# A last group with an order of its own, ScalarE reciprocal deviations, and unread products on TensorE

## The diff under test

The group-wise hooks are replaced, for the last group only, by one written order. The power function of GpSimd is replaced, in all groups, by a logarithm and an exponential on ScalarE. The copy of B and C leaves `softplus` and becomes a step of its own, and the six high copies of a stack become four and two. `unread` steps are new: PE multiplies `ident` by `bout_bc` into `ps_kq`, which nobody reads then; 15 such products of 128x192 in all, at six places of the last group.

```diff
--- before.py
+++ after.py
...
@@ -43,6 +44,7 @@
 GROUP_PAIRS = (8, 8, 8, 8)
 CLASS_AT = 4
 SECOND_HALF = (0, 1, 1)
+HIGH_COPIES = ((0, 0), (0, 1), (1, 0), (1, 1), (0, 2), (1, 2)), ((0, 0), (0, 1), (1, 0), (0, 2), (1, 1), (1, 2))
 SCAN_LAG = 2
 OUTPUT_LAG = 1
 SCAN_TILES = BANK // (max(GROUP_PAIRS) * 2 * OWN)
@@ -89,10 +91,10 @@
         hooks += [["center"]] + 0 * wait + [["attn_turn"], ["project", "soften", "step_bias"]] + 1 * wait
     else:
         hooks += [["soften", "step_bias"]] + wait
-    hooks += [["token_turn"], ["step_size", "softplus", "split"]] + 0 * wait + [["stack"]]
+    hooks += [["token_turn"], ["step_size", "softplus", "copy_bc", "split"]] + 0 * wait + [["stack", "stack_rest"]]
     second = {at: [] for at in SECOND_HALF}
     for at, step in zip(SECOND_HALF, ("softplus", "split", "stack")):
-        second[at].append((step, 1))
+        second[at] += [(s, 1) for s in ((step, "copy_bc") if step == "softplus" else (step, "stack_rest") if step == "stack" else (step,))]
     for i in range(g.nb + SCAN_LAG + OUTPUT_LAG):
         step = [("spread", i), ("scan", i - SCAN_LAG), ("decay", i), ("read", i - SCAN_LAG),
                 ("output", i - SCAN_LAG - OUTPUT_LAG)]
@@ -101,6 +103,18 @@
         hooks += 0 * wait if g is not GROUPS[-1] else []
     hooks += [["quantise"]] + 2 * wait + [["quant_turn"], ["ffn", "finish"], ["store"]]
     return [[(s if isinstance(s, tuple) else (s, 0)) + (g,) for s in hook] for hook in hooks]
+
+
+def last_steps(g):
+
+    names = ("center unread1 attn_turn unread1 project unread5 soften step_bias token_turn unread1 step_size "
+             "unread3 softplus0 copy_bc0 spread0 stack0 stack_rest0 softplus1 split0 decay0 spread1 copy_bc1 "
+             "decay1 split1 scan0 spread2 stack1 read0 decay2 stack_rest1 spread3 output0 scan1 decay3 scan2 "
+             "spread4 spread5 output1 read1 output2 decay4 spread6 output3 scan3 read2 read3 decay5 scan4 "
+             "output4 decay6 read4 scan5 output5 read5 scan6 output6 unread4 read6 quantise quant_turn ffn "
+             "finish store")
+    parts = [(name.rstrip("0123456789"), name) for name in names.split()]
+    return [(step, int(name[len(step):] or 0), g) for step, name in parts]
 
 
 def schedule():
@@ -166,8 +180,9 @@
     order.append(("v", 2, final))
     order.append(("copy_v", 0, final))
     order.append(("mix", 0, final))
-    for steps in waiting + group_hooks(last):
+    for steps in waiting:
         order += steps
+    order += last_steps(last)
     return order
 
 
...
@@ -604,6 +617,10 @@
                 if n == g.last:
                     last.then_inc(mixed, 1)
 
+            def unread_products(count):
+                for _ in range(count):
+                    mm(ps_kq[:, 0:D], ident[:, :], bout_bc[:, :], True, True)
+
             def turn_halves(bank, src, g, source_ready, count, ready):
                 for h in range(2):
                     last = nc.tensor.transpose(bank[0:DH, h * g.M:(h + 1) * g.M], src[0:g.M, h * DH:(h + 1) * DH],
@@ -662,7 +679,7 @@
                     h, jj = divmod(j, NT // 2)
                     third, q = divmod(jj, QUAD // CT)
                     if q == 0 or j == j0:
-                        pe.wait_ge(high_stacked[h], 6 * g.g + (3, 4, 6)[third])
+                        pe.wait_ge(high_stacked[h], 6 * g.g + HIGH_COPIES[h].index((1, third)) + 1)
                         pe.wait_ge(low_stacked[h], 3 * g.g + third + 1)
                     cols = slice((j - j0) * g.M, (j - j0 + 1) * g.M)
                     at = (third * 2 + h) * g.M
@@ -710,6 +727,8 @@
                     place(n)
                 elif step == "mix":
                     mix(n)
+                elif step == "unread":
+                    unread_products(i)
                 elif step == "attn_turn":
                     turn_halves(ps_w[0], attn, n, attn_ready, n.g, attnT_ps)
                 elif step == "project":
@@ -806,6 +825,26 @@
                 fn(s_eps[0:g.M, :], ps_mix[0:g.M, D:D + 1], ACT.Square,
                    scale=EPS ** 0.5).wait_op(attn_ready, g.g, "sem-ge").then_inc(s_eps_ready, 1)
 
+            def inverse_deviation(i, g, count, added, scale=1.0):
+
+                fn(ve[0:g.M, i:i + 1], mv[0:g.M, i, 1:2], ACT.Ln, scale=scale,
+                   bias=added[0:g.M, :]).wait_op(mv_ready[i], count, "sem-ge").then_inc(var_ready[i], 1)
+                fn(rstd[0:g.M, i:i + 1], ve[0:g.M, i:i + 1], ACT.Exp,
+                   scale=-0.5).wait_op(var_ready[i], count, "sem-ge").then_inc(rstd_ready[i], 1)
+
+            def soften(g):
+
+                if g.np:
+                    act.wait_ge(logits_ready, g.g)
+                    fn(e_sb[0:g.M, :], e_sb[0:g.M, :], ACT.Exp, bias=z_stat[0:g.M, 0:1],
+                       accum_out=z_stat[0:g.M, 1:2]).wait_op(z_max, g.g, "sem-ge").then_inc(z_exp, 1)
+                    act.wait_ge(z_exp, g.g)
+                else:
+                    act.wait_ge(consts_ready, 4)
+                fn(z_eps[0:g.M, :], z_stat[0:g.M, 1:2], ACT.Square, scale=EPS ** 0.5).then_inc(z_eps_ready, 1)
+                act.wait_ge(z_eps_ready, g.g + 1)
+                inverse_deviation(1, g, g.g + 1, z_eps)
+
             def turned_copy(dst, g, ps, count, ready):
                 fn(dst[:, :, 0:g.M], ps_w[0][0:DH, 0:2 * g.M].rearrange("p (h t) -> p h t", h=2),
                    ACT.Copy).wait_op(ps, count, "sem-ge").then_inc(ready, 1)
@@ -818,15 +857,19 @@
                 fn(dexp[:, cols], STEP_BANKS[h][0:DH, 0:g.M], ACT.Abs).wait_op(wd_ps, c, "sem-ge").then_inc(abs_ready, 1)
                 fn(dexp[:, cols], dexp[:, cols], ACT.Exp, scale=-1.0).wait_op(abs_ready, c, "sem-ge").then_inc(dexp_ready, 1)
                 fn(dexp[:, cols], dexp[:, cols], ACT.Ln, bias=1.0).wait_op(dexp_ready, c, "sem-ge").then_inc(dln_ready, 1)
+
+            def copy_bc(g, h):
+
+                c, cols = 2 * g.g + h + 1, slice(h * g.M, (h + 1) * g.M)
                 if g.g and h == 0:
                     act.wait_ge(y_ready, g.b0)
                 fn(bc_rep[:, cols], BC_BANKS[h][:, 0:g.M], ACT.Copy).wait_op(bc_ps, c, "sem-ge").then_inc(bc_ready, 1)
 
-            def stack(g, h):
+            def stack(g, h, copies):
 
                 if g.g and h == 0:
                     act.wait_ge(rep_ps, g.b0)
-                for part, third in ((0, 0), (0, 1), (1, 0), (1, 1), (0, 2), (1, 2)):
+                for part, third in HIGH_COPIES[h][copies]:
                     if third == 0:
                         act.wait_ge((part0_ready, part1_ready)[part][h], g.g + 1)
                     at = (third * 2 + h) * g.M
@@ -863,16 +906,25 @@
                     square_sum(n)
                 elif step == "attn_turn":
                     turned_copy(attnT, n, attnT_ps, n.g, attnT_ready)
-                elif step == "soften" and n.np:
-                    act.wait_ge(logits_ready, n.g)
-                    fn(e_sb[0:n.M, :], e_sb[0:n.M, :], ACT.Exp, bias=z_stat[0:n.M, 0:1],
-                       accum_out=z_stat[0:n.M, 1:2]).wait_op(z_max, n.g, "sem-ge").then_inc(z_exp, 1)
+                elif step == "project":
+                    act.wait_ge(s_eps_ready, n.g)
+                    inverse_deviation(0, n, n.g, s_eps)
+                elif step == "soften":
+                    soften(n)
+                elif step == "quantise":
+                    if n.g == 0:
+                        act.wait_ge(pool_consts_ready, 1)
+                    inverse_deviation(2, n, n.g + 1, eps_on_grid, GRID)
                 elif step == "token_turn":
                     turned_copy(xsT, n, xsT_ps, n.g + 1, xsT_ready)
                 elif step == "softplus":
                     soft_plus(n, i)
+                elif step == "copy_bc":
+                    copy_bc(n, i)
                 elif step == "stack":
-                    stack(n, i)
+                    stack(n, i, slice(0, 4))
+                elif step == "stack_rest":
+                    stack(n, i, slice(4, 6))
                 elif step == "decay":
                     decay(n, i)
                 elif step == "quant_turn":
@@ -1121,26 +1173,7 @@
                 p.memset(ident[:, :], 0.0).then_inc(ident_ready, 1)
                 p.affine_select(out=ident[:, :], in_=ident[:, :], compare_op=ALU.not_equal, fill=1.0, base=0,
                                 pattern=[[-1, 128]], channel_multiplier=1).wait_op(ident_ready, 1, "sem-ge").then_inc(ident_ready, 1)
-                p.memset(neghalf[:, :], -0.5).then_inc(pool_consts_ready, 1)
-                p.memset(eps[:, :], EPS).then_inc(pool_consts_ready, 1)
-                p.memset(grid[:, :], 1.0 / 2500.0).then_inc(pool_consts_ready, 1)
-
-            def power(i, g, count):
-                p.tensor_tensor(rstd[0:g.M, i:i + 1], ve[0:g.M, i:i + 1], neghalf[0:g.M, :],
-                                ALU.pow).wait_op(var_ready[i], count, "sem-ge").then_inc(rstd_ready[i], 1)
-
-            def inverse_deviation(i, g, count, added):
```

(39 more changed lines are left out.)

## The program it belongs to

```python
q = einsum('bnf,nfd->bnd', flat, Wq) + bq      # k, v alike: 64 patches, 768 features, 192 columns
attn = einsum('nbc,cnd->bnd', softmax(q.k / sqrt(192)), v)
att = layernorm(attn) * ln_g + ln_b + flat @ p1_w + p1_b
proj = (att @ w0 @ w1 @ w2 @ w3 @ w4) + att @ p2_w      # biases left out here
h = concat(cls_tok, softmax(proj))                      # 65 tokens x 192
x = layernorm(h)
delta = softplus(x @ Wd.T + bd); Bt = x @ WB.T; Ct = x @ WC.T
state = exp(-delta * lam) * state + delta * Bt          # scan over tokens, 192 x 16 states
h = h + (state * Ct) @ Wout.T + bout
x8 = clip(round(layernorm(h) / 0.02))
return h + x8 @ weight_t * 0.0002 + bias
```

## Baseline

| what | value |
|---|---|
| time, median of 2 runs | 473.58 us |
| the profiled execution: its own time | 473.81 us |
| its span on the slowest core (core 6) | 472.1 us |
| spans of the other seven cores | 467.2 to 469.6 us |
| PE busy, share of the span | 393.4 us, 83% |
| DVE, ACT, POOL busy | 134.4, 115.6, 38.5 us |
| chain that ended last: PE, DMA, DVE, POOL, ACT | 45%, 39%, 5%, 3%, 3% |
| of it `ring<-in_wkq` (weights from DRAM) | 37% |
| product 128x192 f32 of `ps_v`, mean of 768 | 346 ns |
| granted clock of PE on core 6 | 0.924 |

### Its profile

The page is one execution under the profiler, slowest core; times in us unless marked ns, Lnnn a source line. Parts: engine busy times, 40 slices in busy tenths (PEclk is TensorE's granted clock), DMA queues, the critical chain, the costliest instruction groups (busy, mean ns, idle before and its releaser), DMA issues.

```text
span 472.1 us, 11269 instructions; the slowest of 8 cores (467.2 to 472.1 us)
## 1 busy us (share of the span) xinstructions
PE 393.4 (83%) x4532; PEld 291.0 (62%) x4532; DVE 134.4 (28%) x391; ACT 115.6 (24%) x412; POOL 38.5 (8%) x129
## 2 busy tenths in 40 slices
PE   0999989798977999997858989978499899878573
PEld 0999876565655667775545767655366677554362
DVE  4000111032220348410103384201023762001494
ACT  1021111026110265111101561111014621111560
POOL 0000000001010110100001110000101201100120
PEclk9999999799987989998979899989789999998578
DMA  7999999999999999999999999999999999980000
GB/s 216 342 278 353 329 332 314 333 327 331 332 333 329 333 326 328 340 326 333 328 337 333 339 330 328 337 332 328 336 325 335 337 324 335 332 278 11 1 0 9
DMA packets 23084, 138.70 MB, mean 294 GB/s; under 512 B 2789, under 2 KB 3386, under 8 KB 14458
## 3 DMA queue, kind: packets, MB, share of 16 engines
q1 hardware_dynamic: 22080, 137.09, 87.9%
q10 hardware_dynamic: 954, 0.89, 0.6%
HBM read 137.58 MB, written 0.40 MB: 292 GB/s over the span
## 4 chain that ended last, share of the span: by engine, by line
PE 45%; DMA 39%; DVE 5%; POOL 3%; issue 3%; ACT 3%; SPq 1%; POOLq 0%; ACTq 0%
DMA ring<-in_wkq 37%; PE ps_w L429 15%; PE ps_kq L429 12%; PE ps_o L429 7%; PE ps_v L429 6%; DMA ring<-in_w3t 2%; PE ps_att L429 2%; PE ps_mix L429 2%; DVE work L1049 1%; PE ps_att L555 1%; SPq L414 1%; ACT d_stack L833 1%; DVE work L1059 1%; POOL rstd L1129 1%; PE ps_w L609 1%
## 5 line engine op out<-in xcount | busy, mean ns | idle before, releaser
L429 PE MATMUL ps_kq<-ring,xring 128*8 128x96 f32 (+1 forms) x2304 | 125.5, 296 | 38.2 <-DMA ring<-in_wkq 38.1
L429 PEld LDWEIGHTS ps_kq<-ring,xring 128*8 128x8 f32 (+1 forms) x2304 | 93.2, 113 | 58.1 <-issue 50.4
L429 PE MATMUL ps_v<-ring,xring 128*64 128x192 f32 x768 | 85.8, 346 | 0.3 <-ACT v_sb L779 0.3
L954 DVE TENSOR_TENSOR kT_sb<-ps_att,p 96x256 f32<-96x256 f32 x32 | 13.4, 420 | 174.0 <-PE ps_att L555 174.0
L429 PEld LDWEIGHTS ps_v<-ring,xring 128*64 128x64 f32 x768 | 47.9, 139 | 23.6 <-issue 16.5
L429 PE MATMUL ps_o<-wout,work 128*128 128x192 f32 (+1 forms) x240 | 42.4, 339 | 1.7 <-DVE work L1059 1.6
L842 ACT ACTIVATE work<-ps_w,neglam 128x128 f32<-128x128 f32 (+1 forms) x120 | 32.4, 348 | 24.8 <-DVE work L1041 24.3
L429 PEld LDWEIGHTS ps_o<-wout,work 128*128 128x128 f32 (+1 forms) x240 | 32.8, 174 | 4.8 <-DVE work L1059 2.9
L1049 DVE TENSOR_TENSOR_SCAN work<-work 128x544 f32<-128x544 f32 (+3 forms) x35 | 33.5, 956 | 0.4 <-ACT work L842 0.3
L784 ACT ACTIVATE prob<-ps_att,smax 40x64 f32<-40x64 f32 x32 | 9.9, 309 | 86.9 <-DVE smax L965 86.9
L795 ACT ACTIVATE probT<-ps_att 128x16 f32<-128x16 f32 x32 | 5.8, 183 | 101.1 <-PE ps_att L429 101.1
(11 more groups left out here) (161 smaller groups left out, 347.9 us busy)
## 6 DMA issues: line engine op xcount, KB each, us to landing
ring<-in_wkq SPq DMA_DIRECT2D x64, 1152.0 KB, 28.6
ring<-in_wv SPq DMA_DIRECT2D x64, 576.0 KB, 27.5
xring<-in_x SPq DMA_DIRECT2D x16, 768.0 KB, 29.1
ring<-in_w3t SPq DMA_DIRECT2D x3, 768.0 KB, 11.7
work<-in_w2t SPq DMA_DIRECT2D x1, 2304.0 KB, 19.5
wout<-in_w1t SPq DMA_DIRECT2D x1, 2304.0 KB, 26.3
wout<-in_wout SPq DMA_DIRECT2D x1, 2304.0 KB, 26.2
ring<-in_w SPq DMA_DIRECT2D x1, 576.0 KB, 4.0
```

The lines of the kernel that those rows point to most:

```text
L429: return nc.tensor.matmul(o, l, r, start=start, stop=stop, skip_group_check=True)
L954: v.tensor_tensor(kT_sb[:, :, :, :].rearrange("p h e c -> p (h e) c"), ps_att[0:DH, 0:256].rearrange("p (i c) -> p i c", c=NB), bk[:, n, : ...
```

## On the chip

The kernel needs nearly the same time, 0.37% less.

The changed kernel takes 472.13 us (median of 31 runs, 470.46 to 480.12) against 473.77 us before (30 runs): a ratio of 0.9963 with a 95% interval of 0.9947 to 0.9979, that is 1.75 us (1.0 to 2.5) under the kernel before. The ratio leaves out the runs in which the cores of one die took longer at a lower granted clock. The profiled execution has a span of 470.6 us on its slowest core, now core 7; the spans of the others are 467.0 to 469.3 us. PE is busy for 397.8 us instead of 393.4, GpSimd for 27.9 instead of 38.5, ScalarE for 122.3 instead of 115.6.

What follows compares the result with a forecast made beforehand. The prediction took DMA queues as the bound until the last weights land, then the last group's chain of steps, with VectorE the limit from delta on. 1.9 + 0.6 = 2.5 us off 473.6 gave 471.1 us, range 468.5 to 473.8.

Steps and rivals of the forecast that it cites:

- Nothing changes while weights are loading: Until the last weights land: DMA queues bound the kernel, so four more ScalarE instructions per group change nothing.
- Each deviation is 0.45 and 0.6 us shorter: Last group: two ScalarE instructions replace GpSimd's add and power; the first deviation gains 0.45 us, the last 0.6.
- At full clock the step size's first four products take 0.6 us instead of 1.23: Last group, PE: fillers hold the clock up to the step size, so its first four products take about 0.6 us.
- the 0.8 us expected: Last group, PE: the turn and the step size's first four products at full clock take about 0.8 us off the path.
- The unread products fit the waits: Last group, PE: fillers of about 0.35 us each at full clock fit the waits between the steps.
- The second half's delta comes at 445.4 instead of 447.44 us, 2.0 us earlier: Last group: the second half's softplus runs ahead of the first decays, so its delta comes at about 445.4 us.
- VectorE's remaining work is unchanged, so the last read moves with delta: After delta: about 11 us of VectorE inputs, scans and reads stay; last read moves from 463.1 to about 461.2 us.
- the 1.9 us of the sum: End of VectorE's work: the last read comes 1.9 us earlier, which contains 1.3 us from the clock and first deviation.
- The way to slower: After the step size: clock falls despite fillers, PE's three unread products delay the spreads; about 475 us, slower given 0.01.
- The sum: Whole kernel: 1.9 us by the last read and 0.6 by the last deviation, 2.5 us off 473.6, so 471.1 us.

## Looking back

### Why the prediction held in its total and missed in three of its steps

The main cause first. The kernel became 1.75 us faster (ratio 0.9963, 0.9947 to 0.9979) because two parts of the change shorten the steps of the last group, while a third part gives most of that back. On cores whose clock doesn't fall late, the last answer, counted from the last group's attention rows, starts at:

| kernel | last answer | difference to the line above |
|---|---|---|
| before | 34.41 | |
| ScalarE deviations alone | 33.33 | -1.08 |
| and the new order | 32.65 | -0.68 |
| and twelve unread products | 32.37 | -0.28 |
| and the three after the step size (the whole change) | 33.94 | +1.57 |

That leaves 0.47 us. The first and the last line are from one chip, the others from a second; on a third the whole change came at 33.24 to 33.97 us. On other cores before, the last answer came as late as 35.47 us; in the changed kernel on the first chip all eight lie within 0.06 us, so the mean over the cores fell by 0.77 us. Timed with the three products taken out, the kernel reached 0.9936 of the kernel before (0.9914 to 0.9957), and with all 15 out 0.9929 (0.9905 to 0.9953).

Point by point:

- *Nothing changes while weights are loading.* Borne out to within 0.3 us. On the two other chips the mean span over the cores differed from that of the kernel before by nearly as much as the mean last answer, whose difference to the 34.71 us of the first chip stands in brackets: -2.52 us (-2.34) without the three products, -2.15 (-1.90) without all 15, -1.16 (-0.91) with the ScalarE deviations alone, +1.07 (+0.92) with the unread products alone, -0.78 (-1.07) with the whole change, and +0.24 (+0.26) with six products in the place of three. The chain of waits still has the load of `in_wkq` as its largest part, 45%.
- *Each deviation is 0.45 and 0.6 us shorter.* Right: the wait of the token rows fell from 1.06 to 0.60 us and the last from 1.20 to 0.60. The ScalarE pair is 0.29 and 0.20 us long; GpSimd's power alone was 0.55 us. This is the largest gain of the change.
- *At full clock the step size's first four products take 0.6 us instead of 1.23.* This step failed. They took 1.15 us. (In the trace before, the same instruction group had taken 1.15 us at 358.26 us, at a granted clock of 1.00, so this could have been read there.) On core 0 of the changed kernel PE had its full clock up to 440.1 us, and its products read:

```profile
436.90 1.15 PE L442 MATMUL ps_w<-xsT,p 96*96 96x128 f32 x4
437.87 1.11 PE L442 MATMUL ps_w<-xsT,wbc 96*128 96x128 f32 x4
438.81 1.11 PE L442 MATMUL ps_o<-xsT,p 96*96 96x128 f32 x4
439.74 1.11 PE L442 MATMUL ps_w<-xsT,wbc 96*128 96x128 f32 x4
440.67 2.10 PE L442 MATMUL ps_kq<-bout_bc,ident 128*128 128x192 f32 x6
```

with these windows (PE, PEld, DVE, ACT and POOL busy, granted clock, DMA share, GB/s):

```profile
437.00:438.00 1.00, 1.00 (x5) 0.85 (x6) 0.00 (x0) 0.00 (x0) 0.00 (x0) 1.00 0.00 0
438.00:439.00 1.00, 1.00 (x6) 0.87 (x5) 0.00 (x0) 0.84 (x3) 0.00 (x0) 1.00 0.00 0
439.00:440.00 1.00, 1.00 (x6) 0.81 (x5) 0.82 (x4) 0.58 (x3) 0.00 (x0) 1.00 0.00 0
440.00:441.00 1.00, 1.00 (x6) 0.99 (x5) 0.83 (x4) 0.93 (x4) 0.00 (x0) 0.56 0.00 0
441.00:442.00 1.00, 1.00 (x5) 1.00 (x4) 0.21 (x2) 0.91 (x4) 0.00 (x0) 0.50 0.02 8
```

  From one group of four to the next it is 0.93 to 0.97 us at a granted clock of 1.00; at 0.50, in the kernel before, it was 1.05 us for the first and 0.93 us for the others. They read their moving operand with a stride of eight elements (`"p (t b) -> p b t"`); whether the stride sets the pace was not tried. The page "TensorE: Matmul & The Clock Gate" of the Trainium skill, in the section "Wait — 56ns, not 53.3ns?", gives the distance of two matmuls as their columns over the clock, with 2.5 ns more at the full clock, so about twice as long at the low one. The unread products show that ratio (0.34 and 0.63 us, next point), and these don't, so here the measurement decides. Only the turn before them gained from the clock, 0.66 to 0.42 us. Of the 0.8 us expected there were 0.3: 0.24 from the turn and 0.07 from the first group.
- *The unread products fit the waits.* Right for twelve, wrong for the three after the step size. The wait there is short, 0.3 us before and with the three taken out, since the same step that feeds PE feeds the stack. And the clock fell while PE was busy: on core 0 it had been busy without a break since 436.9 us and fell at 440.1. Five unread products at full clock took 1.72 us from start to the next instruction (0.34 each), the three at half clock 1.9 us (0.63 each). With six in the place of three the last answer moved another 1.33 us in the mean.
- *The second half's delta comes at 445.4 instead of 447.44 us, 2.0 us earlier.* This step failed. From the attention rows it came at 13.39 us against 13.45 on an undisturbed core before. The order puts the second half's softplus early on ScalarE, but VectorE's part, `split1`, stands behind the first and the second batch's inputs in the list. These wait for the first two spreads, and the spreads wait for the three products. ScalarE had finished at 444.93 us, and VectorE wrote delta at 446.30. The prediction had read "softplus ahead of the decays" as "delta ahead of them". Without the three products delta comes at 12.05 us, which is 1.4 of the 2.0 us; there ScalarE's softplus, behind its six stack copies, ends last.
- *VectorE's remaining work is unchanged, so the last read moves with delta.* Right as a rule: from the first product into `ps_o` to the last read it is 11.5 us in both kernels, on undisturbed cores. But as delta didn't move, the last read didn't either (29.26 against 29.13 us on core 6 before), and the 1.9 us of the sum were not there.
- *The way to slower.* Its mechanism came true, PE still at its three products when the first stack is ready, at 1.57 us; it was taken as the rival of the forecast and is a part of the result. Each product took 0.63 us there, not the 0.5 to 0.6 expected. It ended on the faster side because the deviations and the order bring 1.76 us.
- *The sum.* 2.5 us forecast, 1.75 measured. That the time lay in the range is luck in part: the largest term, 1.9 us by the last read, was absent, and the last group's stages explain 0.47 us on undisturbed cores and 0.77 in the mean. Some of the rest is the slowest core's, since the late cores before had up to 1.06 us more. On core 0 before, 0.75 us of this came ahead of the last read. There the clock came back at 453.5 us, 23.4 us after the attention rows, against 20.9 on core 6, and eight output products at the low clock stood between two spreads on the chain:

```profile
450.00 0.43 PE ps_w L429 x4
450.42 2.67 PE ps_o L429 x8
453.09 0.44 PE ps_w L429 x4
```

  The new order puts that second spread ahead of the outputs (`spread4 spread5 output1`). In the changed kernel the clock came back only 23.6 us after the attention rows on core 3, and the last read still ended at 29.27 us, as on the others. The other 0.31 us are the last turn and product (0.31 and 0.34 us instead of 0.45 and 0.50 on core 0 before), which the four unread products at the end keep at the full clock. Up to about 1 us of the measured gain stays unexplained; the interval's lower end, 1.0 us, is close to what the stages show, and on the third chip the whole change measured 0.9984 (0.9957 to 1.0011).

### What to carry to other kernels

Filling PE's waits with unread products to hold its clock is worth trying only where the products that follow get faster with the clock, which the trace tells before a line is written: compare the same shape at both granted clocks. The step size's first group took 1.15 us at the full clock and 1.23 at the low one. Fill only waits longer than the fill at the low clock, since PE works in order and an unread product ahead of the next step is paid in full. When an order is written by hand, follow each step through every engine's part of it; the part that ends the chain may be another engine's, further down the list. Small per-row arithmetic on the path belongs on the engine with the shortest single instruction, here ScalarE's logarithm and exponential instead of GpSimd's power.

### What the runs showed of the hardware

- Products of 96x96 and 96x128 weights with 128 strided f32 columns took 0.41 us each in every kernel (means of 412 to 428 ns over the groups of 16 and 32 such instructions of a core), at either clock, and behind the first group four started every 0.93 to 0.97 us.
- The clock fell from 1.00 to 0.50 at different points of the same steps: at 440.1 us on core 0 of the changed kernel, with PE busy without a break since 436.9, while with six products in the place of the three it fell on core 0 at about 435.5, during the step size, and was back at about 438.9, before the sixth product ended.
- GpSimd waited for VectorE. In the changed kernel its subtraction took 1.30 us, started beside a scan. Without the three unread products it began 0.3 us ahead of the scan and took 0.42 us. On core 0 of the changed kernel:

```profile
446.14 1.30 POOL L1200 TENSOR_TENSOR d_part<-delta,d_part 96x128 bf16<-96x128 f32 x1
447.63 1.12 POOL L1207 COPY d_stack<-d_part 32x128 bf16<-32x128 bf16 x3 [0.19 <-POOL d_part L1200]
```

```profile
445.94 1.28 DVE L1101 TENSOR_TENSOR_SCAN work<-work 128x544 f32<-128x544 f32 x1
```

  It ended 0.22 us after the scan. The page "SBUF — State Buffer" of the Trainium skill, section "SBUF: two separate sides", says that a VectorE instruction with two SBUF inputs and a GpSimd instruction that reads SBUF take turns at one pair of ports, each for its whole length; the trace agrees, with 1.30 us beside the scan for an instruction that took 0.42 us ahead of it. The copies behind it were shorter (1.12 us instead of 1.87), so the GpSimd chain as a whole lost only 0.2 us: from delta to the first product into `ps_o` it is 4.34 us, and was 4.15.
